# Message stages of a graph kernel: block numbers loaded once per eight groups, loops placed at the head of a block of instructions

### What is the reference?

```python
def layer1(x):                        # L1; the stages called edge1 and node1
    h_src, h_dst = x[src], x[dst]
    h = silu(concat([h_src, h_dst, edge_attr_50]) @ msg_W1 + msg_b1)
    messages = h @ msg_W2 + msg_b2
    aggregated = segment_sum(messages, dst, num_segments=12500)
    ...
def layer2(x):                        # L2: edge2, node2
    ss, vs = s1[src], v1[src]         # per edge: products with edge_attr_4 and w(edge_attr_8)
    S = segment_sum(m_s, dst); V = segment_sum(m_v, dst)
    ...
def layer3(x):                        # L3: edge3, node3
    msg = where(edge_type == 0, x[src] @ W_data.T + b_data, x[src] @ W_control.T + b_control)
    agg = segment_sum(msg, dst)
    ...
x = layernorm(x + layer0(x))          # L0: segment_max over src of x[dst]; place, send, max, node0
x = layernorm(x + layer1(x))          # and so on for layer2, layer3
```

### What does the change do?

A second new function, `block_numbers`, loads n block numbers into n registers by one instruction, without the check at run time. SP in edge1 (16 numbers) and DVE in edge1 (16), edge2 and edge3 (32 each) call it in the first of eight groups; `load_blocks` is gone. In these stages DVE's lags grow by 4 (edge1) or 6 (edge2, edge3) in all steps, so that the load stands at b == 0 and the order of the steps stays. PE's program is the same.

```diff
-    with eng.Fori(1, groups // depth) as i:
+    with turns(eng, 1, groups // depth) as i:
...
+def turns(eng, first, end):
+
+    kw = {}
+    if eng.engine != mybir.EngineType.PE:
+        kw = dict(head_slot={eng.engine: 0})
+    return eng.bass.Fori(first, end, engines=[eng.engine], **kw)
+
+
+def block_numbers(nc, S, engine, first, n):
+
+    return nc.values_load_multi_w_load_instructions(
+        S.blk[0:1, bass.ds(first, n)], engines=[engine], min_val=0, max_val=NBLK - 1,
+        skip_runtime_bounds_check_because="count clamps every block number to NBLK - 1")[1]
...
-    block = agg[:, bass.ds(at[k], 1), :].rearrange("p a c -> p (a c)")
+    block = agg[:, bass.ds(at[b * G2 + k], 1), :].rearrange("p a c -> p (a c)")
...
+            def step(s, g, b, r):
+                if b == 0:
+                    at[:] = block_numbers(nc, S, mybir.EngineType.SP, g * G2, DEEP * G2)
                 o, n = before(b, r, NB, DEEP)
...
                 for k in range(G2):
-                    at = sp.value_load(S.blk[0:1, bass.ds(g * G2 + k, 1)], min_val=0, max_val=NBLK - 1)
-                    sp.dma_start(fd[b % 2][:, k, :], S.tab_b[bass.ds(at * P, P), :]).then_inc(s_fd[b], 16)
+                    sp.dma_start(fd[b % 2][:, k, :], S.tab_b[bass.ds(at[b * G2 + k] * P, P), :]).then_inc(s_fd[b], 16)
...
-                    at[:] = load_blocks(v, S, g)
+                    if b == 0:
+                        at[:] = block_numbers(nc, S, mybir.EngineType.DVE, g * G2, DEEP * G2)
...
-            runs(GT, [0, 1, 4, 4, 4, 2], DEEP, v, step)
+            runs(GT, [4, 5, 8, 8, 8, 6], DEEP, v, step)
...
-                    blocks[:] = nc.values_load_multi_w_load_instructions(
-                        S.blk[0:1, bass.ds(g * G, G)], engines=[mybir.EngineType.DVE], min_val=0, max_val=NBLK - 1)[1]
+                    if b == 0:
+                        blocks[:] = block_numbers(nc, S, mybir.EngineType.DVE, g * G, DEEP * G)
...
-            runs(GT, [2, 0, 2, 0, 2, 0, 2, 0, 0, 2, 0, 0], DEEP, v, step)
+            runs(GT, [8, 6, 8, 6, 8, 6, 8, 6, 6, 8, 6, 6], DEEP, v, step)
...
-            runs(GT, [2, 0, 2, 0, 2, 0, 2, 0, 2], DEEP, v, step)
+            runs(GT, [8, 6, 8, 6, 8, 6, 8, 6, 8], DEEP, v, step)
```

More of the change, by code:

```diff
@@ L195, in _ @@
             rec = S.records.rearrange("(p j) c -> p j c", p=P)
-            with sp.Fori(0, NT // 26) as i:
+            with turns(sp, 0, NT // 26) as i:
                 sp.dma_start(rec[:, bass.ds(i * 26, 26), :], tmpl[:]).then_inc(s_fill, 16)
@@ L433, in _ @@
             rounds = TM // G // DEEP
-            with sp.Fori(0, rounds) as i:
+            with turns(sp, 0, rounds) as i:
                 for b in range(DEEP):
@@ L727, in step @@
                     if b == 0:
[L728 to L731, removed]
+                        at[:] = block_numbers(nc, S, mybir.EngineType.PE, g * G, DEEP * G)
                     pe.wait_ge(s_ohT[b], r + 1)
@@ L1122, in one_hot @@
                            ALU.is_equal)
-def load_blocks(v, S, g):
-    return [v.value_load(S.blk[0:1, bass.ds(g * G2 + k, 1)], min_val=0, max_val=NBLK - 1) for k in range(G2)]
 def add_to_block(v, agg, at, psA, b, r, k, s_C, s_half, s_acc, depth=NB):
-    block = agg[:, bass.ds(at[k], 1), :].rearrange("p a c -> p (a c)")
+    block = agg[:, bass.ds(at[b * G2 + k], 1), :].rearrange("p a c -> p (a c)")
     if k == 0:
@@ L1176, in _ @@
                 sp.dma_start(we[EP * k + NE:EP * k + NE + 1, k, :], a.L1_gnn_msg_b1.rearrange("(a d) -> a d", a=1)).then_inc(s_w, 16)
+            at = []
             def step(s, g, b, r):
+                if b == 0:
+                    at[:] = block_numbers(nc, S, mybir.EngineType.SP, g * G2, DEEP * G2)
                 o, n = before(b, r, NB, DEEP)
@@ L1655, in add @@
                 half = psA[b % 2][k // 2]
-                rows = agg[:, bass.ds(blocks[k], 1), :].rearrange("p a c -> p (a c)")
+                rows = agg[:, bass.ds(blocks[b * G + k], 1), :].rearrange("p a c -> p (a c)")
                 if k == 0:
@@ L2075, in step @@
                 if s == 0:
-                    at[:] = nc.values_load_multi_w_load_instructions(
-                        S.blk[0:1, bass.ds(g * G, G)], engines=[mybir.EngineType.DVE], min_val=0, max_val=NBLK - 1)[1]
+                    if b == 0:
+                        at[:] = block_numbers(nc, S, mybir.EngineType.DVE, g * G, DEEP * G)
                 elif s % 2 == 1:
@@ L2087, in step @@
                     k -= 1
-                    rows = agg[:, bass.ds(at[k], 1), 0:D].rearrange("p a c -> p (a c)")
+                    rows = agg[:, bass.ds(at[b * G + k], 1), 0:D].rearrange("p a c -> p (a c)")
                     if k == 0:
```

### Where does the old version spend its time?

One profiled execution on the slowest core, in us unless ns is written; L12 is line 12 of the kernel. 1 busy time (PEld: TensorE's weight loads), 2 busy tenths in 40 slices (PEclk: granted clock), 3 DMA queues, 4 the chain that ended last, 5 costly groups with the idle time before them and its releaser, 6 DMA issues. The chain is left out here.

```text
span 16179.3 us, 247413 instructions
## 1 busy us (share of the span) xinstructions
PE 9474.0 (59%) x54753; PEld 7569.9 (47%) x54950; DVE 8173.1 (51%) x20048; ACT 4346.6 (27%) x13907; POOL 9110.9 (56%) x9951
## 2 busy tenths in 40 slices
PE   4555555533333368788888888666666675333333
PEld 2244444433333357677777776444444464222223
DVE  6666666633333346565656564555555543333334
ACT  6522222210000035433333333333333332000001
POOL 9866666666666643455545552455555523666664
PEclk9977777766666689899999999777777766555555
DMA  4022222222222258555555554111111121111113
GB/s 162 8 40 40 41 40 40 40 57 66 65 65 65 63 172 281 176 155 154 156 152 156 154 155 104 43 41 40 41 41 41 41 27 47 43 42 42 43 43 49
DMA packets 2004067, 1307.23 MB, mean 81 GB/s; under 512 B 1477267, under 2 KB 1755599, under 8 KB 2003970
## 3 DMA queue, kind: packets, MB, share of 16 engines
q1 hardware_dynamic: 1679682, 604.85, 15.9%
q0 software_dynamic: 324288, 701.18, 15.3%
HBM read 939.12 MB, written 372.83 MB: 81 GB/s over the span
## 5 line engine op out<-in xcount | busy, mean ns | idle before, releaser
L1113 POOL DMA_INDIRECT edge_fs<-tab_a,edge_ix x1664 | 1572.7, 945 | 1611.2 <-DVE edge_ix L1210 1118.7
L2059 POOL DMA_INDIRECT edge_ys<-tab,edge_ix x1664 | 1577.6, 948 | 1388.0 <-ACT edge_dl L2050 837.2
L1605 POOL DMA_INDIRECT edge_sv<-tab,edge_ix x1664 | 1622.8, 975 | 1298.4 <-ACT edge_dl L1620 790.8
L465 POOL DMA_INDIRECT records<-place_pl,place_place x1568 | 1577.7, 1006 | 1030.2 <-issue 990.1
L642 POOL DMA_INDIRECT by_src<-send_row,send_pl x1664 | 1661.9, 999 | 837.6 <-issue 828.3
L2103 PE MATMUL edge_psA<-edge_ys,edge_oh 128*128 128x128 f32 x3328 | 861.4, 440 | 1731.1 <-DVE edge_oh L2083 720.6
L2103 PEld LDWEIGHTS edge_psA<-edge_ys,edge_oh 128*128 128x128 f32 x3328 | 740.9, 328 | 1851.6 <-DVE agg L2092 1310.8
L735 PE MATMUL send_psX<-x_res,send_ohT 128*128 x3328 | 702.4, 377 | 1527.3 <-DVE send_ohT L679 1237.7
L1720 PE MATMUL edge_psA<-edge_oh,edge_m 128*128 128x128 f32 x6656 | 1137.2, 335 | 476.5 <-issue 273.2
L1257 PE MATMUL edge_psH<-edge_fd,edge_ohT 128*128 128x256 f32 x3328 | 1065.0, 402 | 526.3 <-ACT edge_eT L1237 238.4
L735 PEld LDWEIGHTS send_psX<-x_res,send_ohT 128*128 128x128 f32 x3328 | 612.4, 275 | 1583.9 <-issue 1583.6
(11 more groups left out here) (345 smaller groups left out, 24103.4 us busy)
## 6 DMA issues: line engine op xcount, KB each, us to landing
edge_fd<-tab_b SPq DMA_DIRECT2D x1664, 128.0 KB
max_row<-by_src SPq DMA_DIRECT2D x392, 256.0 KB
running<-max_back POOLq DMA_DIRECT2D x392, 256.0 KB
records<-count_tmpl SPq DMA_DIRECT2D x64, 858.0 KB
send_pl<-records SPq DMA_DIRECT2D x416, 132.0 KB
edge_pl<-records SPq DMA_DIRECT2D x832, 50.0 KB
place_pl<-in_edge_attr SPq DMA_DIRECT2D x390, 100.0 KB
by_src<-send_row,send_pl POOLq DMA_INDIRECT x1664
```

Of the source, the lines that this page charges most:

```text
L465: pool.indirect_dma_start(S.records[:], bass.IndirectOffsetOnAxis(ap=place[b][:, k:k + 1], axis=0), pl[b][:, k, :], None, bounds_check=bou ...
L1113: pool.indirect_dma_start(rows[b % len(rows)][:, k, :], None, table[:], bass.IndirectOffsetOnAxis(ap=ix[b][:, k:k + 1], axis=0)).then_inc( ...
L1605: pool.indirect_dma_start(sv[b % NSV][:, k, :], None, S.tab_2[:], bass.IndirectOffsetOnAxis(ap=ix[b % NSV][:, k:k + 1], axis=0)).then_inc( ...
L2059: pool.indirect_dma_start(ys[b][:, k, :], None, table, bass.IndirectOffsetOnAxis(ap=ix[b][:, k:k + 1], axis=0)).then_inc(s_got[b], 16)
```

### How fast was the old version?

| | us |
|---|---|
| median of 3 timed runs | 13,727.37 |
| lowest, highest | 13,704.97, 13,729.44 |
| span of the profiled execution | 16,179.3 |
| of it edge1 | 3,073 |
| of it place, send, edge2, edge3 | 2,595, 2,505, 2,840, 2,508 |

### Faster or slower?

Change in run time: -1.6%.

The changed kernel takes 13,501 us (median of 4), the kernel before 13,725 us beside it: ratio 0.9842, 95% interval 0.9831 to 0.9854, faster by 1.6%. The forecast was 13,570, a gain of 158 us; measured were 224. Measured once more, on the chip of the last experiments, it was 0.9847 (0.9834 to 0.9861).

A forecast was written before the change was run, and what follows sets the result against it. POOL's indirect DMAs were taken to pace place, send, edge2 and edge3, and SP's fd round to hold edge1 above PE's floor. 13,727 − 166 (edge1) + 8 (stalls at loops) = 13,570 us, rounded; range 13,350 to 13,765.

The forecast's parts named there:

- The place and the mechanism: Edge1: SP's fd round, 6.19 us per two groups, holds PE above its floor; without SP's loads PE becomes the limit.
- Rival 1: Whole kernel: no change, 13,727 us, if POOL stages run 2.5% slower and edge1 already runs at 2.95; 0.24 with rival 3.
- The term of edge1: Edge1: pace falls from 3.20 to 3.00 us a group over 832 groups, −166 us, bounds −116 and −208.
- The loads: SP in edge1: 1,664 loads become 104; chain falls to 2.44–2.83 us a group, 2.58–2.97 with the load of 16.
- The jumps: Ends of seven looped stages: one stall of about 1.4 us each, +8 us taken, between 0 and 15.
- DVE's loads in edge2 and edge3: One load of 32 numbers per eight groups replaces four per group; POOL's pace covers it: 0.
- rival 4: Edge2 and edge3: slower, 13,802 us; each load of 32 holds DVE 2.23 us and turns wait, +232 us; chance 0.08.
- DVE's loads in edge1: Edge1: DVE's turn of 2.81 us shrinks, but DVE waits for PE, so nothing ends earlier: 0.
- The stalls and the borders: DVE's loops crossing instruction-block borders get late instructions, up to 1,399 ns; without them the profiled span falls to 14,500–15,500 us.
- rival 2: More than the sum: late instructions cost timed runs too, POOL's gap being 0.25 us unprofiled; 13,364 us, chance 0.20.
- Rival 3: Edge1: SP's chain's landing time grows by what the issue gives up; no gain, 13,727 us; chance 0.24 with rival 1.

The follow-up runs named there:

- SP's part alone: Kernel before, with only SP's edge1 loads changed to 16 block numbers at once, unchecked: 13,490 us, 0.9859; repeated beside the changed kernel, 13,496 us, 0.9848.
- placement alone: Kernel before, with all loops placed at the head of an instruction block and every load as before: 13,686 us against 13,688, ratio 1.0001.
- the borders on purpose: Changed kernel with DVE's loops started at slot 200 of a block instead of 0, so they cross a border: 13,493 us, 0.9858 of the kernel before.

### Why was the prediction right, and where it was not?

**The place and the mechanism** were right: edge1, SP's round through fd, with PE as the next limit. The waits show it, us in total, times and longest, 6,200 to 8,300 us. The kernel before, profiled again:

```profile
PEld edge_psH L1257 <- issue: 112.6, 274, 1.3
...
PEld edge_psH L1257 <- DMA edge_fd<-tab_b: 50.9, 113, 1.2
...
PE edge_psH L1257 <- DMA edge_fd<-tab_b: 27.1, 81, 1.0
```

and the changed kernel (no such row is left for PE itself):

```profile
PEld edge_psH L1268 <- issue: 6.1, 20, 0.9
...
PEld edge_psH L1268 <- DMA edge_fd<-tab_b: 1.8, 8, 0.3
```

Rows of 51 and 27 us, in three quarters of the stage, stood for a limit worth 210 in the whole of it: not every wait on the landing goes under that name, others show as "issue" (112.6 us for the same weight loads in that stretch before, 6.1 after). The 89 of 100 groups above show the limit better. Rival 1 leaned on the smallness of such a row, and fell with SP's part alone.

**The term of edge1** was the one mis-sized: −166 us forecast, −210 measured. Its lower end was right as a number, 3.00 us a group against 2,493/832 = 3.00, and in part by luck: the pace inside the stage is 2.92, under the 2.95 to 3.06 that I took for PE's floor, and the other 64 us are the stage's start and end (832 × 2.92 = 2,429). Its upper end was not right: 3.20, as what the timed runs left, against 2,703/832 = 3.25. I had pieced that remainder together from two estimates that both missed. The four POOL stages take 8,601 us, not 8,408: four undisturbed DMAs leave out what a stage waits besides. All the rest takes 13,693 − 8,601 − 2,703 = 2,389 us, not the 2,658 that I kept from the disturbed profile. The errors, 193 and 269 us, have opposite signs and cancel for the most part, which is luck. Rival 1's own condition, the four stages 2.5% slower in timed runs, was all but met (2.3%); edge1 stood above PE's pace all the same because the rest was shorter by more. The chain itself, read from one round, was 6.19 us; over the stage it is 6.31.

**The loads.** My bounds for the chain without them were 2.44 to 2.83, or 2.58 to 2.97 with the load of 16; the round came to 2.75, with a landing 0.51 us longer that this sum held at 2.20. The 1.12 us for 16 numbers, worked out from PE's row, are 0.97. The 200 ns per register of the Trainium skill (Runtime: NRT & Kernel Launch, section Instruction fetch mechanics) would have been 3.2 us; the trace disagrees, 61 ns each, for numbers that this kernel keeps on the chip.

**The jumps**, +8 us between 0 and 15: placement alone gave 1.0001, between −12 and +14 us. Not told from zero. All that they left is in the instruction queue, 74 packets against the 48 of the earlier trace rows.

**DVE's loads in edge2 and edge3**, 0: right. Edge2 has 2,180 us before and after, edge3 2,120 and 2,119; rival 4 did not happen.

**DVE's loads in edge1**, 0: right in the changed kernel, by luck. "DVE waits for PE, so nothing ends earlier by it" overlooked that nothing must end earlier for something to end later: alone, DVE's part costs 36 us, through the landing of fd. Beside SP's part, which has taken the round off the path, it is free. The add's idle time behind "issue", which I expected to go, fell from 417 to 67 us between 6,200 and 8,300 us.

**The stalls and the borders** were the step that failed outright. I fitted a shift of 172 to 235 instructions by which just the loops with stalls would cross a border, and made rival 2 and a forecast of the span (14,500 to 15,500 us, measured 13,490) of it. A free parameter fitted to five loops is little evidence, and SP's loops, which no shift fitted, spoke against it, as did the 48 packets. The rule of the Trainium skill named there (the same section: a taken branch out of the two pages held waits for a fetch) is not tested by the borders on purpose: a loop of 118 to 184 instructions across one border lies in two blocks. The runs show that one border costs nothing (0.9858, against 0.9865 without placement). Deciding by the rows that the timed runs hold little of the stalls was right: no profile but the first has any. Rival 2's gap of 0.25 us did not come either: POOL waits 506.8 us behind "issue" over 1,663 gaps in edge3, 0.30 each, in both profiles.

**Rival 3** was half right: the landing does grow, by 0.51 us, most of the 0.64 that the two issues moved together. The 0.68 between psH and the first issue it does not give back, and no change would have needed that too.

### What carries over to other kernels?

When a profile spans far more than the timed runs, rebuild the stages from undisturbed stretches, and profile the unchanged kernel again before explaining its stalls. Where two buffers tie a DMA to the consumer, add up the whole round, from the end of use to the next use, and compare it with the busiest engine: whatever an engine does between that wait and the issue (here register loads and their checks) is paid in every round, and can be done ahead in one go. Shortening an engine that waits is not free by itself: here an earlier DVE cost 36 us while the round was the limit, because rows landed later.

### What was not expected of the hardware?

One execution of a program showed control instructions of 0.7 to 1.4 us on DVE and SP and spanned 16,179 us; another execution of the same program under the profiler showed none and spanned 13,693.

A checked load of one block number on SP takes 0.64 us of its stream (1.17 against 0.53 us between two issues); the load is 268 ns of it, and the check, with its register operation of 152 ns and the gaps, 0.26 (0.91 against 1.17). Sixteen in one load take 972 ns.

The landing of 128 KB differs with work that leaves the loads alone: with DVE's adds earlier, or `pl` issued by ACT, it was 0.08 to 0.21 us longer of 2.21.
